# ScalarE in place of SyncE begins the store and the two broadcasts of the inverse softmax sums

**Profiler page.** One profiled execution on the slowest core, in us unless ns is written; L12 is line 12 of the kernel. 1 busy time (PEld: TensorE's weight loads), 2 busy tenths in 40 slices (PEclk: granted clock), 3 DMA queues, 4 the chain that ended last, 5 costly groups with the idle time before them and its releaser, 6 DMA issues.

```text
span 1253.0 us, 18846 instructions
## 1 busy us (share of the span) xinstructions
PE 1164.9 (93%) x5680; PEld 799.2 (64%) x5680; DVE 1007.6 (80%) x1366; ACT 700.9 (56%) x1601; POOL 661.0 (53%) x496
## 2 busy tenths in 40 slices
PE   5989999999999999999999999999767999999995
PEld 4755565566556556556565566566346888888885
DVE  3698989899899988989998898999644666777764
ACT  2466566566666656666575666666433455444551
POOL 1455565565656665566566565666314244444354
PEclk9999999999999999999999999999977999999998
DMA  6378787788978878887887888788861010111011
GB/s 264 71 186 190 172 199 184 187 200 200 207 183 197 196 184 198 202 205 190 197 199 182 194 203 202 181 195 197 207 180 51 18 51 33 50 50 43 24 34 34
DMA packets 108686, 192.35 MB, mean 154 GB/s; under 512 B 30056, under 2 KB 67312, under 8 KB 108016
## 3 DMA queue, kind: packets, MB, share of 16 engines
q1 hardware_dynamic: 107376, 187.80, 61.0%
q10 hardware_dynamic: 1280, 4.20, 1.4%
HBM read 44.06 MB, written 9.44 MB: 43 GB/s over the span
## 4 chain that ended last, share of the span: by engine, by line
PE 42%; SPq 26%; DVE 12%; DMA 6%; issue 6%; ACT 4%; POOL 2%; POOLq 0%; DVEq 0%; ACTq 0%
SPq L329 23%; PE u_bank L479 8%; DMA arena<-arena 5%; DVE arena L961 4%; PE s_bank L619 4%; PE s_bank L620 4%; PE s_bank L621 4%; PE s_bank L515 3%; PE q_bank L449 3%; DVE neg_max L1014 3%; PE s_bank L516 3%; PE s_bank L517 3%; PE z_bank L638 2%; PE z_bank L636 2%; PE z_bank L637 2%
## 5 line engine op out<-in xcount | busy, mean ns | idle before, releaser
L791 ACT ACTIVATE arena<-s_bank,neg_max 128x512 f32<-128x512 f32 x512 | 347.3, 684 | 201.9 <-DVE neg_max L1014 196.5
L1014 DVE TENSOR_REDUCE neg_max<-s_bank 128x2 f32<-128x1024 f32 x256 | 307.0, 1199 | 45.4 <-PE s_bank L517 44.1
L961 DVE STREAM_TRANSPOSE arena<-arena 128x1024 f32<-128x1024 f32 x256 | 315.5, 1232 | 5.5 <-DMA arena<-arena 5.3
L479 PE MATMUL u_bank<-arena,v_lat 128*64 128x512 f32 x1024 | 250.1, 610 | 25.2 <-DMA arena<-arena 25.0
L1236 POOL TENSOR_TENSOR q_lo<-roped,q_hi 128x512 fp32r<-128x512 f32 x128 | 167.5, 1308 | 194.5 <-ACT q_hi L741 194.5
L515 PE MATMUL s_bank<-k_split,q_hi 128*128 128x512 f32 x512 | 215.4, 421 | 7.6 <-POOL q_lo L1236 4.9
L517 PE MATMUL s_bank<-k_split,q_lo 128*128 128x512 f32 x512 | 201.7, 394 | 0.0
L516 PE MATMUL s_bank<-k_split,q_hi 128*128 128x512 f32 x512 | 201.3, 393 | 0.0
L1277 POOL TENSOR_TENSOR u_lo<-arena,u_hi 128x512 fp32r<-128x512 f32 x64 | 87.1, 1363 | 168.8 <-ACT u_hi L858 168.8
L479 PEld LDWEIGHTS u_bank<-arena,v_lat 128*64 128x64 f32 x1024 | 62.9, 137 | 147.8 <-issue 111.0
L515 PEld LDWEIGHTS s_bank<-k_split,q_hi 128*128 128x128 f32 x512 | 96.6, 189 | 77.6 <-POOL q_lo L1236 37.9
(11 more groups left out here) (148 smaller groups left out, 2108.8 us busy)
## 6 DMA issues: line engine op xcount, KB each, us to landing
arena<-arena SPq DMA_DIRECT2D x1024, 128.0 KB, 2.4
inv_b<-inv_scratch SPq DMA_DIRECT2D x128, 128.0 KB, 3.4
x_t<-in_xT SPq DMA_DIRECT2D x8, 512.0 KB, 5.7
x_b<-in_x SPq DMA_DIRECT2D x8, 512.0 KB, 6.0
k_split<-k_split ACTq DMA_DIRECT2D x16, 256.0 KB, 3.6
x_scratch<-z SPq DMA_DIRECT2D x8, 512.0 KB, 3.9
x_t<-x_scratch SPq DMA_DIRECT2D x8, 512.0 KB, 3.9
x_b<-x_scratch SPq DMA_DIRECT2D x8, 512.0 KB, 3.3
```

The source lines that it names most:

```text
L479: mm = pe.matmul(u_bank[64 * h:64 * h + 64, :], v_lat[:, kt], rhs, start=(kt == 0), stop=(kt == TT - 1))
L791: e = act.activation(probs[:, k % 2, m * SEQ:(m + 1) * SEQ], s_bank[k % 2][:, m], ACT.Exp, bias=neg_max[:, S.buf, j:j + 1], accum_out=sums ...
L961: dve.transpose(rows[:, k // 2, 8 * (k % 2):8 * (k % 2) + 8], probs[:, k % 2].rearrange("p (a g c) -> p a g c", a=8, g=4)).then_inc(turned ...
L1014: dve.tensor_reduce(neg_max[:, S.buf, 2 * k:2 * k + 2], s_bank[k % 2][:], AX.X, ALU.max, negate=True).then_inc(rowmax[k], 1)
```

**Timings so far.**

| what | value |
| --- | --- |
| median of 3 executions | 1251.37 us (1251.16 to 1257.11) |
| the profiled execution: own time, span | 1254.82 us, 1253.0 us |
| busy in the span: TensorE, VectorE, ScalarE, GpSimd | 93%, 80%, 56%, 53% |
| busy from 400 to 800 us: TensorE, VectorE, ScalarE | 387.39, 366.19, 251.41 us |
| mean granted TensorE clock from 400 to 800 us | 1.00 |
| busy share of the 16 DMA engines from 400 to 800 us | 0.83 |
| transfers of L329 | 1024, 128 KB counted for each, median 2.4 us from issue to landing |
| broadcasts of L336 | 128, median 3.4 us from issue to landing |
| chain that ended last, largest parts | PE 42%, SPq 26% (L329 alone 23%), DVE 12%, DMA 6% |

**Computes.**

```python
q = (x @ wq_a_w + wq_a_b) @ wq_b_w + wq_b_b          # 16 heads of 128 + 64 (rotary)
ckv = x @ wkv_a_w + wkv_a_b                          # 64 latent + 64 rotary
kv = (compressed_kv @ wkv_b_w + wkv_b_b)             # keys 128 and values 128 of each head
scores = jnp.einsum('bqhd,bkhd->bhqk', qf, kf) / math.sqrt(V_HD)
probs = jax.nn.softmax(scores, axis=-1)
out = jnp.einsum('bhqk,bkhd->bqhd', probs, v)
x = _layernorm(x + out.reshape(bs, seq_len, -1) @ wo_w + wo_b)
x = _layernorm(x + _L0_ffn_ref(x, ...))              # 6 routed and 2 shared experts
```

**Modification.** ScalarE now issues the store of the inverse sums of pair R behind its second pair of exponentials (block 1), and the two broadcasts behind the fourth (block 3), ahead of `query_high(Q, 1)`. SyncE keeps the 16 transfers of each pair, without the wait for `u_raw_set`; for the very last pair, which has no later step, SyncE still does all three.

```diff
+        def spread_rows(eng, S):
+            for h in range(2):
+                rows = inv_dram[S.buf].rearrange("(i c) q -> i (c q)", i=4)[:, h * P:h * P + P]
+                eng.dma_start(inv_b[64 * h:64 * h + 64, S.buf].rearrange("p (i c) -> p i c", i=4),
+                              rows.rearrange("(a i) c -> a i c", a=1).to_broadcast([64, 4, P]))\
+                    .then_inc(inv_loaded[S.buf], 16)
+
...
-            def regroup(S):
-
-                sp.wait_ge(inv_turned, S.n2)
-                sp.dma_start(inv_dram[S.buf], inv_t[:]).then_inc(inv_stored, 16)
+            def regroup(S, spread=False):
+
+                if spread:
+                    sp.wait_ge(inv_turned, S.n2)
+                    sp.dma_start(inv_dram[S.buf], inv_t[:]).then_inc(inv_stored, 16)
                 sp.wait_ge(turned[3], S.n2)
                 sp.wait_ge(pv, S.n2)
-                sp.wait_ge(u_raw_set, S.n2)
                 for pi in range(4):
                     for g in range(4):
                         sp.dma_start(probs_t[32 * g:32 * g + 32, S.buf, pi * 1024:(pi + 1) * 1024],
                                      turn_b[32 * pi:32 * pi + 32, S.buf, g * 1024:(g + 1) * 1024])\
                             .then_inc(pt_set[S.buf], 16)
-
-                sp.wait_ge(inv_stored, S.count("stored", S.b * 128 + 16 * S.pair + 16))
-                for h in range(2):
-                    rows = inv_dram[S.buf].rearrange("(i c) q -> i (c q)", i=4)[:, h * P:h * P + P]
-                    sp.dma_start(inv_b[64 * h:64 * h + 64, S.buf].rearrange("p (i c) -> p i c", i=4),
-                                 rows.rearrange("(a i) c -> a i c", a=1).to_broadcast([64, 4, P]))\
-                        .then_inc(inv_loaded[S.buf], 16)
+                if spread:
+                    sp.wait_ge(inv_stored, S.count("stored", S.b * 128 + 16 * S.pair + 16))
+                    sp.wait_ge(u_raw_set, S.n2)
+                    spread_rows(sp, S)
...
-            regroup(Item(sp, last, PAIRS - 1))
+            regroup(Item(sp, last, PAIRS - 1), True)
...
+            def inverse_out(R):
+                act.wait_ge(inv_turned, R.n2)
+                act.dma_start(inv_dram[R.buf], inv_t[:]).then_inc(inv_stored, 16)
+
+            def inverse_in(R):
+                act.wait_ge(inv_stored, R.count("stored", R.b * 128 + 16 * R.pair + 16))
+                spread_rows(act, R)
+
...
+                    if k == 1 and R is not None:
+                        inverse_out(R)
                     if k == 3:
+                        if R is not None:
+                            inverse_in(R)
                         if values is not None:
                             values_out(values)
                         if Q is not None:
```

**Forecast.** TensorE was taken as nearly full (387.39 of 400 us), SyncE's load costing time only where regrouped squares land too late for the value products. The sum was 1251.4 - 17 + 1.5, about 1236 us, range 1222 to 1248.

**Outcome.** Run time went up by 3.8%.

The changed kernel takes 1301.28 us (median; 1297.8 to 1303.11), the kernel before beside it 1252.35 us: a ratio of 1.0375 with a 95% interval of 1.0356 to 1.0394, so it is slower by 47 us by the ratio (the two medians stand 49 us apart). The profiled execution spans 1300.2 us. (1236 us was forecast, with a range of 1222 to 1248.)

What follows compares the result with a forecast made beforehand.

Steps and rivals of the forecast that it cites:

- What the change adds to ScalarE: Attention stage, ScalarE: about 1.8 us of issuing per pair, mostly in idle time; the shifts add 1.5 us to the sum.
- The transfers that ScalarE issues fall into its idle time: Attention: store into 0.80 us ahead of the query evacuation, broadcasts into 1.00 us ahead of the second cast, about 0.3 later.
- SyncE's relief: Attention: about 1.9 us less issuing per pair, transfers about 0.5 us sooner; removes 17 of TensorE's 25.0 us waits for squares.
- The way to the other side: Attention: ScalarE's delays pass by GpSimd to scores, 0.3 us per 64 steps, exponentials likewise: 38 added, 1264 us; slower: chance 0.07.

**Why the prediction was wrong.**

A gain of 15 us was forecast, a loss of 47 us measured. The main cause is that ScalarE's loop over the batches no longer runs without fetching instructions. Instructions came in packets of 8 KB, and within a pass three of them lay 129 and 124 to 127 of ScalarE's records apart, from which I estimate blocks of 128 instructions. With 32 more instructions in the loop, and 15 more ahead of it, the loop touches by this count four such blocks in place of three, and at each of the six jumps back the engine stands still, 5.8 us in the mean, while packets come: at the jump shown above at 576.05 us in the first gap and at 578.58 us in the second. With the same changed kernel moved on by 20 instructions of satisfied waits, so that the loop lies in three blocks, the time was 1258.3 us instead of 1301.3, with 16 packets in that instruction queue instead of 46.

- **What the change adds to ScalarE: 1.5 us in the sum.** That is the step that failed. The sum counted the time of issuing three transfers per pair, and left out that four more instructions in each of eight unrolled steps are also code: fetching it cost 43 us. The row to read was the instruction queue: before the change it brought nothing from 260 to 860 us, so the loops ran without fetching; after it 25 packets came from 260 to 820 us. That it is the code and not the transfers was shown on the kernel before: 32 idle instructions more in the loop gave 1255.67 us, 40 gave 1274.99 us.
- **The fetch costs more than ScalarE's idle time.** Over six passes the changed kernel took 46.5 us longer than before. TensorE waited 29.0 us for the missing exponentials, and its matmuls, the same in number, took 17.9 us longer, as the granted clock was at half (0.5) for 6.8 us behind each jump. At one jump it stood idle for 4.24 us, and its score products then took 0.63 us instead of 0.39. Another 5.0 us are the wait for the copy told below, and the waits for the squares were 5.9 us shorter.
- **The transfers that ScalarE issues fall into its idle time.** Right for most steps: the broadcasts were issued while exponentials ran, and the next cast still waited 1.27 us for GpSimd. Wrong for one step in each batch: there the second broadcast took 1.59 to 1.74 us to issue, ScalarE stood idle for 1.1 us ahead of its copy of the next batch's values, and TensorE waited for that copy, 5.8 us in all. With the loop moved on the wait is 5.7 us, more than the 4.2 us that its waits for the squares fell by, and that kernel took 1.0035 of the time before. It is absent before, with the broadcasts issued one block later, and with the store moved alone. Why the issue took so long there was not measured.
- **SyncE's relief takes away 17 of 25.0 us of waits for the squares.** Right in direction, wrong in size: it took away 3 us in the changed kernel and 4.2 us without the fetching. It starts the squares 0.87 us sooner (0.5 was forecast), but ScalarE issues the broadcasts at the same time as SyncE its last transfers, and the last one then lands 4.3 us after its issue instead of 2.4. From the last transpose to the last square it is 14.0 us instead of 13.7. With the broadcasts issued one block later the squares were there after 12.1 us, their waits came to 16.6 us, and the kernel took 1247.9 us, 0.9951 of before; with the store moved alone, and the broadcasts behind SyncE's own transfers, the waits came to 13.6 us and the time to 1245.4 us. So the relief is real, about 7 to 9 us and not 17. The last squares landed late, 4.3 us after their issue, only in the two kernels in which ScalarE's queue has broadcasts beside them, and after 2.4 to 2.5 us in the other three; how the broadcasts delay them was not shown.
- **The way to the other side.** The forecast named delays that pass over GpSimd to the scores, 1264 us. That did not happen: the scores waited 36.7 us for the low query halves, against 37.9 before. The time came out on that side for a reason that wasn't among the rivals.

Left open: how the broadcasts hold up the transfers was not measured. Nor was each half of the cost of a fetch, the gap and the clock, run by itself, nor the late landing without the wait for the copy.

**What to carry to other kernels.**

Count the instructions that a change adds inside a hardware loop, all unrolled steps together, and where the loop begins; if the instruction queue brings packets within the loop after a change and brought none before (here 25 from 260 to 820 us), look there first. A few idle instructions ahead of the loop can repair it, and tell the fetch from the rest of the change: here 20 took 1301.3 us down to 1258.3. A transfer moved to another engine's queue no longer stands behind the ones that it followed (here the last square landed 4.3 us after its issue in place of 2.4), and the engine that issues it may be late for its next instruction (here by 1.1 us, ahead of the copy of the values). So place it at a time when no critical transfer is about to land and nothing that TensorE waits for stands right behind it: here one block later was worth 10 us for both together.

**What the runs showed of the hardware.**

- Instructions came in packets of 8 KB (46 of them, 0.38 MB, in the changed kernel). A loop of 270 instructions on ScalarE ran without fetching, with no packet from 260 to 800 us, when it lay in three blocks of 128 by the count above, an estimate from distances of 124 to 129 records between packets; it fetched five packets in each pass when its two ends touched four. The step is sharp: 3 instructions short of the block by this count 1255.67 us, eight more, with 5 beyond its start, 1274.99 us.
- The cost was not the same in two kernels whose loops touch four blocks by this count: in the one that begins two instructions ahead of a block there were two gaps at a jump, 3.40 and 2.20 us, and 43 us in all; in the one that begins 17 ahead of it one gap of up to 4.0 us, and 21 us in all. That the start alone makes the difference was not run.
- ScalarE issued a 128 KB broadcast in 0.64 us in the median while its exponentials ran on, but in up to 1.74 us in the changed kernel, and then the instruction behind it came late. The broadcast took longer to land, 4.1 us in the median from this queue against 3.4 us behind SyncE's transfers, and 3.6 us from ScalarE's queue one block later.
